# Two transformer layers on eight cores: the table lookup's wide select in one instruction, the expert router in small groups over heads 1 to 8, and packed lookup columns in 15 chunks

## The chip, the cores and the metric

One Trainium2 chip, all 8 of its cores. The metric is the device time of one execution in microseconds (us), taken on the slowest core. The engines of a core are TensorE (PE in the profile, with PEld for its weight loads), VectorE (DVE), ScalarE (ACT), GpSimd (POOL) and SyncE (SP), which issues most transfers.

## What is computed

Two layers, each with attention and a feed-forward part that meet in a gate, on `x` of 4 sequences x 512 positions x 256:

```
for each layer:
    xn = layernorm(x)
    s  = attention(xn)          # 16 heads, causal; layer 0 and 1 differ in their projections
    g  = silu(ffn(xn))
    x  = x + s * g

layer 0 ffn: 7 routed experts + 1 shared one; the router takes logits = xn @ Wr + br, picks the two
             largest of logits + gate_bias, and weighs the experts by a softmax over those two logits
layer 1 ffn: weights come from a table of 16 floats: w = lut[idx], idx int32 of 0..15
             gate, up: 688 x 256;  down: 256 x 688
             out = (silu(x @ gate.T) * (x @ up.T)) @ down.T
```

## The kernel before

Two cores share a sequence. Both compute layer 0 for all 512 positions; in layer 1 each takes two of the four query tiles of 128. Every product runs as three passes of a split into a high and a low part (`matmul3`). The stages follow one another with a barrier of all engines between: layer 0's heads (`heads(..., 0)`), the experts (`experts`), the stage between the layers (`between`), layer 1's heads (`heads(..., 1)`), and the end (`finish`: layer 1's feed-forward and both output projections).

Each engine runs its own queue in the order in which the code is written; there is no scheduler. The heads go in pairs (`p`, `e`): h = 2p + e. For one head TensorE makes the scores (L852), VectorE takes row maxima (`maxes`, L1020, `hd_negmax`), ScalarE takes the exponential (`exps`, L938), TensorE turns the probabilities (L873), ScalarE copies them (L947), and TensorE multiplies by the values (L881). In the even head of a pair the queries and keys of the next pair are projected and rotated (`turns`: VectorE L1005, L1006, L1008, and in layer 0 the sums on GpSimd, L1107; in layer 1 the sums on VectorE too, L1014). In the odd head of layer 0 VectorE writes the low parts of the next weights (`folds.vector`, L394 to L400).

**The table lookup** (names `all_lut_*`) makes layer 1's feed-forward weights, 16 chunks of 288 columns each, beside the other work of the stages:

- `lut_prepare` (VectorE): a byte copy of the indices (L278), bit 0 (L279), and four masks (L285): bits 1 to 3, and one that marks the padding.
- `lut_leaves` (GpSimd, L294; in layer 1 four of eight on ScalarE, L303): eight products, each of which resolves bit 0.
- `lut_select` (VectorE, L318): three levels of predicated copies, 8 to 4 to 2 to 1. The first, wide level (4 x 288 per partition) is two instructions of 576; then one of 576 and one of 288.
- `lut_high` (ScalarE, L329) and `lut_low` (GpSimd, L337): the split; the leaves of the next chunk wait for the latter, as there is one leaf buffer.

`chunk_of` says which pair, or which expert, carries which chunk: chunk 0 at the start, 1 to 5 in layer 0's heads, 6 to 8 beside the experts, 9 between the layers, 10 to 15 in layer 1's heads. After a chunk's leaves, the wide level stands in layer 0 in the next pair's `turns`, between queries and keys; beside the experts at the end of the next expert's turn; in layer 1 its first half stands at the head of `turns`, and its second half after `maxes(h, 1)`.

**The router** (names `hd_route*`, class `Router`) is a chain of 29 tiny VectorE instructions (128 x 4 to 128 x 32), each of which waits for the one before. It is placed behind the last `maxes` of heads 0 (8 instructions), 1 (6), 2 (7) and 5 (8).

## Time and profile before

| | us |
|---|---|
| median of 3 runs | 424.85 (423.82 to 426.55) |
| the profiled execution: its time | 424.79 |
| its span on core 5, the slowest | 423.0 |
| spans of the eight cores | 418.8 to 423.0 |

| engine | busy us | share of the span |
|---|---|---|
| PE | 338.7 | 80% |
| DVE | 298.2 | 70% |
| ACT | 224.3 | 53% |
| POOL | 176.5 | 42% |

All rows are of core 5, from one execution. Start times count from the start of its span. A busy share is an average over stages of which each has its own limit. The part of the time that lies outside the span is 424.79 - 423.0 = 1.8 us. "idle before <- X" after a row is time in which the engine stood idle ahead of it, and what ended that. Where rows of equal instructions follow one another, they are merged, with xN. L12 is line 12 of the kernel before; in the kernel after, lines are numbered some 4 lower or 2 to 8 lower.

### The profile page before, as it was taken

The page shows a single profiled execution, that of the slowest core. Times are in us where ns is not written, and L with a number is a line of the kernel's source. Part 1 is how long each engine was busy: PE and PEld are TensorE (multiplying, and loading weights), DVE is VectorE, ACT ScalarE, POOL GpSimd, SP SyncE. Part 2 cuts the span into 40 slices and gives each one's busy share as a digit, 9 for nine tenths or more (in the row PEclk, how much of TensorE's full clock was granted, in tenths as well). Part 3 has the DMA queues.
Part 4 walks back from the last instruction along what each step waited for, and adds up shares of the span by engine and source line. Part 5 has one row for each costly group of instructions (what it writes and reads, how often), then busy time and mean ns, then how long its engine had stood idle before and what let it go on. Part 6 is the DMA issues. An engine that isn't in the chain of part 4 may idle for free. (4 is left out here: it accounts for less than half of the span.)

```text
span 423.0 us, 5950 instructions; the slowest of 8 cores (418.8 to 423.0 us)
## 1 busy us (share of the span) xinstructions
PE 338.7 (80%) x1772; PEld 240.2 (57%) x1772; DVE 298.2 (70%) x639; ACT 224.3 (53%) x570; POOL 176.5 (42%) x202
## 2 busy tenths in 40 slices
PE   5776959989889777999996978597778866667795
PEld 3553636556566443777774746465556544444595
DVE  2778885998888882029989888599546787777231
ACT  2733545665855654346272725344627666776430
POOL 1085234568778831429595941313002222324100
PEclk9989799999899979899999998778969999998899
DMA  7521003304331110414628150045000101000000
GB/s 198 142 64 44 19 2 101 88 3 102 83 107 40 41 35 6 134 68 149 222 78 239 40 187 7 2 121 191 2 0 7 34 17 30 13 24 17 11 1 25
DMA packets 17128, 28.48 MB, mean 67 GB/s; under 512 B 3172, under 2 KB 9664, under 8 KB 16968
## 3 DMA queue, kind: packets, MB, share of 16 engines
q1 hardware_dynamic: 15080, 26.04, 20.7%
q10 hardware_dynamic: 2016, 2.07, 1.8%
q8 instruction: 14, 0.23, 0.2%
q14 instruction: 18, 0.15, 0.1%
HBM read 27.78 MB, written 0.32 MB: 66 GB/s over the span
## 5 line engine op out<-in xcount | busy, mean ns | idle before, releaser
L294 POOL TENSOR_SCALAR all_lut_leaf<-all_lut_bit,all_lut_steps,all_lut_table 128x288 f32<-128x288 int32 x104 | 65.3, 642 | 47.7 <-DVE all_lut_bits L285 47.0
L938 ACT ACTIVATE hd_probs<-hd_s_ps,hd_negmax 128x128 f32<-128x128 f32 (+2 forms) x96 | 51.7, 544 | 58.2 <-DVE hd_negmax L1020 57.7
L318 DVE COPY_PREDICATED all_lut_leaf<-all_lut_bits,all_lut_leaf 128x576 f32<-128x576 uint8 x64 | 59.2, 944 | 17.4 <-ACT all_lut_leaf L303 10.8
L873 PE MATMUL hd_t_ps<-all_identity,hd_probs 128*128 128x128 f32 x256 | 41.7, 288 | 12.9 <-ACT hd_probsT L947 12.6
L1020 DVE TENSOR_REDUCE hd_negmax<-hd_s_ps 128x1 f32<-128x128 f32 (+2 forms) x96 | 44.6, 500 | 8.7 <-PE hd_s_ps L854 5.9
L873 PEld LDWEIGHTS hd_t_ps<-all_identity,hd_probs 128*128 128x128 f32 x256 | 30.0, 147 | 28.2 <-issue 22.1
L337 POOL TENSOR_TENSOR all_lut_weights_lo<-all_lut_leaf,all_lut_weights_hi 128x288 fp32r<-128x288 f32 x16 | 13.3, 833 | 71.0 <-ACT all_lut_weights_hi L329 71.0
L947 ACT ACTIVATE hd_probsT<-hd_t_ps 128x128 f32<-128x128 f32 (+1 forms) x64 | 25.4, 432 | 22.3 <-PE hd_t_ps L873 22.3
L852 PE MATMUL hd_s_ps<-at0i_KE,hd_QE 128*128 128x128 f32 (+3 forms) x64 | 27.3, 541 | 6.1 <-ACT hd_probs L938 3.2
L1111 POOL TENSOR_TENSOR head_outputs<-head_outputs_unsplit,head_outputs 128x512 fp32r<-128x512 f32 (+1 forms) x14 | 15.0, 1072 | 23.0 <-ACT head_outputs L953 22.7
L852 PE MATMUL hd_s_ps<-at0i_KO,hd_QO 128*128 128x128 f32 (+3 forms) x64 | 22.1, 455 | 2.6 <-ACT hd_probs L938 2.6
L1342 DVE SCALAR_TENSOR_TENSOR moe_UL<-moe_up_ps,moe_b_up,moe_UH 128x512 fp32r<-128x512 f32 x16 | 11.2, 741 | 18.4 <-ACT moe_UH L1294 18.4
L852 PE MATMUL hd_s_ps<-at_KE,hd_QE 128*128 128x256 f32 (+1 forms) x32 | 14.1, 523 | 11.8 <-ACT hd_probs L938 9.6
L881 PE MATMUL hd_o_ps<-hd_probsT,at0i_V 128*64 128x512 f32 (+3 forms) x128 | 21.1, 477 | 1.4 <-ACT hd_probsT L947 1.4
L852 PE MATMUL hd_s_ps<-at_KO,hd_QO 128*128 128x256 f32 (+1 forms) x32 | 14.8, 548 | 9.1 <-ACT hd_probs L938 9.1
L1307 ACT ACTIVATE moe_GH<-moe_G 128x512 fp32r<-128x512 f32 x16 | 9.6, 634 | 21.3 <-DVE moe_G L1366 21.3
L1107 POOL TENSOR_TENSOR hd_QE<-all_gate,hd_RS 64x512 f32<-64x512 f32 x7 | 11.0, 1568 | 20.2 <-DVE hd_RS L1008 19.4
L938 ACT ACTIVATION_READ_ACCUMULATOR hd_probs<-hd_s_ps,hd_negmax 128x1 f32 x96 | 19.1, 199 | 0.0
L78 PE MATMUL moe_down_ps<-moe_GH,moe_hi_down 128*128 128x512 f32 x32 | 13.0, 406 | 6.8 <-DVE moe_GL L1371 6.8
L852 PEld LDWEIGHTS hd_s_ps<-at0i_KE,hd_QE 128*128 128x128 f32 x64 | 13.1, 243 | 9.2 <-issue 7.8
L881 PEld LDWEIGHTS hd_o_ps<-hd_probsT,at0i_V 128*64 128x64 f32 x128 | 9.1, 147 | 14.1 <-issue 11.1
L1212 POOL TENSOR_TENSOR moe_lo_up<-at_moe_raw_up,moe_hi_up 128x512 fp32r<-128x512 f32 x8 | 10.3, 1283 | 15.9 <-ACT moe_hi_up L1288 15.9
(315 smaller groups left out, 980.8 us busy)
## 6 DMA issues: line engine op xcount, KB each, us to landing
weights_to_fold<-in_fold SPq DMA_DIRECT2D x8, 640.0 KB, 4.8
at0i_stage_fold<-in_fold SPq DMA_DIRECT2D x8, 448.0 KB, 5.1
...
```

Source lines behind the costliest of these rows:

```text
L78: nc.tensor.matmul(out, w_hi, x_hi, start=first, stop=False)
L294: nc.gpsimd.tensor_scalar(g["leaf"][:, i, :], g["bit0"][:], g["steps"][:, i:i + 1], g["table"][:, 2 * i:2 * i + 1], ALU.mult, ALU.add).the ...
L318: nc.vector.copy_predicated(at[:, part, 0, :], mask, at[:, part, gap, :]).then_inc(lut.level_done, 1)
L337: nc.gpsimd.tensor_tensor(g["LL"][:, cols], g["leaf"][:, 0, :], plain(g["LH"][:, cols]), ALU.subtract).then_inc(lut.lo, 1)
L852: nc.tensor.matmul(out, q[:, p % 2, i * P:(i + 1) * P], kk[:, p % st.kbuf, 0:SEES[i] * P], start=True, stop=False)
L873: mm = nc.tensor.transpose(t_ps[i % 2][:, j * P:(j + 1) * P], PR[:, h % BACK, starts[i] + j, :], ident[:])
L881: mm = nc.tensor.matmul(o_ps[e * LAT:(e + 1) * LAT, FIRST[j] * P:NQ], st.V[:, j, :], PT[:, e, j, FIRST[j] * P:NQ], start=j == 0, stop=j == ...
L938: nc.scalar.activation(PR[:, h % BACK, starts[i]:starts[i + 1], :], score(h, i).rearrange("p (j n) -> p j n", j=SEES[i]), ACT.Exp, bias=NM ...
L947: nc.scalar.activation(PT[:, h % 2, 0:SEES[i], i * P:(i + 1) * P], t_ps[i % 2][:, 0:SEES[i] * P].rearrange("p (j n) -> p j n", j=SEES[i]), ...
L1020: nc.vector.tensor_reduce(NM[:, h % BACK, i:i + 1], score(h, i), AX.X, ALU.max, negate=True).then_inc(s.max_done, 1)
L1111: nc.gpsimd.tensor_tensor(st.outs.lo[:, p, :], scaled(p), plain(st.outs.hi[:, p, :]), ALU.subtract).then_inc(s.o_lo, 1)
L1342: ins = V.scalar_tensor_tensor(out=UL[:, e % 2, m, :], in0=ups[e % 2][:, m, :], scalar=b_up[:, e, m:m + 1], in1=plain(UH[:, e % 2, m, :]), ...
```

## The change

1. **Wide select.** In layer 1's heads, beside the experts, and for the last chunk of layer 0's heads the first level is one instruction of 4 x 288. In layer 1 it stands as a whole after `maxes(h, 1)`; nothing of it is left ahead of `turns`. Elsewhere in layer 0's heads it stays in two pieces, where it was.
2. **Router.** Its 29 instructions are the same, in six groups ahead of the weight split (odd heads) or of `turns` (even heads): the highest value in heads 1 and 3 (`vector_highest`: 4 and 2 instructions), the pick in heads 2 and 4 (4 each), the two logits in head 5 (7), the probabilities in head 8 (8). ScalarE's two exponentials go from head 3 to head 6.
3. **Packed columns.** 688 columns in place of 768 leave 4288 of 4320 columns in use: 15 chunks of 288. The chunk between the layers is gone (its preparation, leaves, selects, split). The padding is 0 and is not masked: the fourth mask of every chunk and the zeroing copy (L322) go. `finish` computes on 48 partitions in its last tile of 688.

```diff
-LUT_COLS = 2 * DC * INTER_PAD + IT * D
-LUT_CHUNKS = 16
+LUT_CHUNKS = 15
+LUT_CHUNK = 288
+LUT_USED = 2 * DC * INTER + IT * D
+LUT_PREPARED = 5
-SELECTS = ((1, slice(0, 2)), (1, slice(2, 4)), (2, slice(0, 2)), (3, slice(0, 1)))
+FIRST_WHOLE, FIRST_LEFT, FIRST_RIGHT = (1, slice(0, 4)), (1, slice(0, 2)), (1, slice(2, 4))
+FIRST_LEVEL, FIRST_PIECES, LATER_LEVELS = (FIRST_WHOLE,), (FIRST_LEFT, FIRST_RIGHT), ((2, slice(0, 2)), (3, slice(0, 1)))
-LUT_START, LUT_HEADS0, LUT_EXPERTS, LUT_BETWEEN, LUT_HEADS1 = 0, range(1, 6), range(6, 9), 9, range(10, 16)
+LUT_START, LUT_HEADS0, LUT_EXPERTS, LUT_HEADS1 = 0, range(1, 6), range(6, 9), range(9, 15)
...
@@ lut_prepare
-    for bit in (1, 2, 3, 0):
-        if bit == 0:
-            dve.wait_ge(lut.bits_done, 6 * chunk + 5)
-        every = sum((1 << bit if bit else LUT) << (8 * i) for i in range(WORD))
+    for bit in range(1, LUT_BITS):
+        every = sum((1 << bit) << (8 * i) for i in range(WORD))
...
@@ lut_select
-    for step in steps:
-        level, part = SELECTS[step]
-        pairs, gap = LUT_HALF >> level, 1 << (level - 1)
+    for level, part in steps:
+        pairs, gap, width = LUT_HALF >> level, 1 << (level - 1), part.stop - part.start
...
-    if chunk == LUT_CHUNKS - 1 and count - 1 in steps:
-
-        dve.wait_ge(lut.level_done, count * LUT_CHUNKS)
-        nc.vector.copy_predicated(leaf[:, 0, LUT_CHUNK - D:], bits[:, 0, LUT_CHUNK - D:], g["zero"][:].to_broadcast([P, D])).then_inc(lut.zeroed, 1)
...
@@ heads, ScalarE
-                if h == 3 and layer == 0:
+                if h == 6 and layer == 0:
                     router.scalar(nc, act)
@@ heads, VectorE
             def turns(p):
 
-                if layer == 1 and p - 2 in chunk_of:
-                    lut_select(nc, dve, g, lut, chunk_of[p - 2], FIRST_HALF)
                 for i, kind in enumerate(KINDS_ROPED):
                     if kind == "key" and p - 2 in chunk_of:
-                        lut_select(nc, dve, g, lut, chunk_of[p - 2], FIRST_LEVEL)
+                        lut_select(nc, dve, g, lut, chunk_of[p - 2], FIRST_PIECES)
...
                 if h >= 1:
                     (normalise if h - 1 >= HEADS - 2 else invert)(h - 1)
+                if layer == 0:
+                    if h in (1, 3):
+                        router.vector_highest(nc, dve, h // 2)
+                    if h in (2, 4):
+                        router.vector_pick(nc, dve, h // 2 - 1)
+                    if h == 5:
+                        router.vector_logits(nc, dve)
+                    if h == 8:
+                        router.vector_probs(nc, dve)
                 if e == 1 and p >= 2:
                     out_scaled(p - 2)
...
                 maxes(h, TILES - 1)
-                if layer == 0:
-                    if h < 2:
-                        router.vector_pick(nc, dve, h)
-                    if h == 2:
-                        router.vector_logits(nc, dve)
-                    if h == 5:
-                        router.vector_probs(nc, dve)
-                if e == 0 and p - 1 in chunk_of:
-                    placed = () if p + 1 == PAIRS else (FIRST_LEVEL if layer == 0 else FIRST_HALF)
-                    if len(placed) < len(FIRST_LEVEL):
-                        lut_select(nc, dve, g, lut, chunk_of[p - 1], FIRST_LEVEL[len(placed):])
+                if e == 0 and p - 1 in chunk_of and (layer == 1 or p + 1 == PAIRS):
+                    lut_select(nc, dve, g, lut, chunk_of[p - 1], FIRST_LEVEL)
...
@@ between: lut_high, lut_prepare, lut_select, lut_leaves and lut_low of LUT_BETWEEN are taken out
...
@@ finish
+    rows = lambda m: min(P, INTER - m * P)
...
-                        mm = matmul3(nc, gu_ps[m % 3][:, which, :], LH[:, cols], LL[:, cols], XH[:, c, :], XL[:, c, :],
+                        mm = matmul3(nc, gu_ps[m % 3][0:rows(m), which, :], LH[:, cols], LL[:, cols], XH[:, c, :], XL[:, c, :],
```

VectorE's queue in one pair of layer 1's heads, from the odd head's row maxima to the even head's, before (the first COPY_PREDICATED is the first half of the wide level, the second its second half):

```order
L1020 TENSOR_REDUCE hd_negmax<-hd_s_ps 128x1 x2
L1027 RECIPROCAL hd_inv_sums<-hd_sums 128x2
L318 COPY_PREDICATED all_lut_leaf<-all_lut_bits,all_lut_leaf 128x2x288
L1005 TENSOR_TENSOR hd_RS<-hd_pj_ps,loaded_ahead 128x256
L1006 TENSOR_TENSOR all_gate<-hd_pj_ps,loaded_ahead 128x256
L1008 STREAM_SHUFFLE hd_RS<-hd_RS 128x256
L1014 TENSOR_TENSOR hd_QE<-all_gate,hd_RS 64x256
L1014 TENSOR_TENSOR hd_QO<-all_gate,hd_RS 64x256
L1020 TENSOR_REDUCE hd_negmax<-hd_s_ps 128x1
L318 COPY_PREDICATED all_lut_leaf<-all_lut_bits,all_lut_leaf 128x2x288
L1020 TENSOR_REDUCE hd_negmax<-hd_s_ps 128x1
```

and of the change:

```order
L1016 TENSOR_REDUCE hd_negmax<-hd_s_ps 128x1 x2
L1023 RECIPROCAL hd_inv_sums<-hd_sums 128x2
L1001 TENSOR_TENSOR hd_RS<-hd_pj_ps,loaded_ahead 128x256
L1002 TENSOR_TENSOR all_gate<-hd_pj_ps,loaded_ahead 128x256
L1004 STREAM_SHUFFLE hd_RS<-hd_RS 128x256
L1010 TENSOR_TENSOR hd_QE<-all_gate,hd_RS 64x256
L1010 TENSOR_TENSOR hd_QO<-all_gate,hd_RS 64x256
L1016 TENSOR_REDUCE hd_negmax<-hd_s_ps 128x1
L317 COPY_PREDICATED all_lut_leaf<-all_lut_bits,all_lut_leaf 128x4x288
L1016 TENSOR_REDUCE hd_negmax<-hd_s_ps 128x1
```

The half that stood ahead of the rotation (`hd_RS`) is gone from there, and the whole level stands between the two row maxima of the even and the odd head.

VectorE's queue in layer 0 from head 0's last row maxima to head 1's weight split, before (`hd_route` and `hd_route_row` are the router's tiles):

```order
L1020 TENSOR_REDUCE hd_negmax<-hd_s_ps 128x1
L664 MEMSET hd_route 128x32
L665 TENSOR_TENSOR hd_route<-at_moe_logits,at_moe_b_select 128x4x7
L666 TENSOR_REDUCE hd_route_row<-hd_route 128x4
L667 TENSOR_TENSOR hd_route<-hd_route,hd_route_row 128x32
L668 TENSOR_TENSOR hd_route<-hd_route,at_moe_lane 128x32
L669 TENSOR_REDUCE hd_route_row<-hd_route 128x4
L670 TENSOR_TENSOR hd_route<-hd_route,hd_route_row 128x32
L671 SCALAR_TENSOR_TENSOR hd_route<-hd_route 128x32
L1020 TENSOR_REDUCE hd_negmax<-hd_s_ps 128x1 x3
L1027 RECIPROCAL hd_inv_sums<-hd_sums 128x4
L394 TENSOR_TENSOR at0i_w_latent_lo<-hd_fold_ps,at0i_w_latent_hi 128x128
```

and of the change:

```order
L1016 TENSOR_REDUCE hd_negmax<-hd_s_ps 128x1 x4
L1023 RECIPROCAL hd_inv_sums<-hd_sums 128x4
L656 MEMSET hd_route 128x32
L657 TENSOR_TENSOR hd_route<-at_moe_logits,at_moe_b_select 128x4x7
L658 TENSOR_REDUCE hd_route_row<-hd_route 128x4
L659 TENSOR_TENSOR hd_route<-hd_route,hd_route_row 128x32
L387 TENSOR_TENSOR at0i_w_latent_lo<-hd_fold_ps,at0i_w_latent_hi 128x128
L390 TENSOR_TENSOR folded_50<-hd_fold_ps,folded_50 128x256
L393 TENSOR_TENSOR at0i_plain_lo<-at0i_stage_plain,at0i_plain_hi 128x384
L1016 TENSOR_REDUCE hd_negmax<-hd_s_ps 128x1 x4
L1023 RECIPROCAL hd_inv_sums<-hd_sums 128x4
L666 TENSOR_TENSOR hd_route<-hd_route,at_moe_lane 128x32
```

Eight router instructions stood between head 0's last row maxima and head 1's first three; now the four are one run (x4), and the first four router instructions follow the reciprocal, ahead of the split.

VectorE's queue beside the experts, the turn in which a chunk's leaves end, before:

```order
L1342 SCALAR_TENSOR_TENSOR moe_UL<-moe_up_ps,moe_b_up,moe_UH 128x512 x2
L1366 TENSOR_TENSOR moe_G<-moe_UP,all_gate 128x512 x2
L1357 SCALAR_TENSOR_TENSOR moe_UP<-moe_up_ps,moe_b_up,moe_prob_b 128x512 x2
L1371 TENSOR_TENSOR moe_GL<-moe_G,moe_GH 128x512 x2
L318 COPY_PREDICATED all_lut_leaf<-all_lut_bits,all_lut_leaf 128x2x288 x2
```

and of the change:

```order
L1338 SCALAR_TENSOR_TENSOR moe_UL<-moe_up_ps,moe_b_up,moe_UH 128x512 x2
L1362 TENSOR_TENSOR moe_G<-moe_UP,all_gate 128x512 x2
L1353 SCALAR_TENSOR_TENSOR moe_UP<-moe_up_ps,moe_b_up,moe_prob_b 128x512 x2
L1367 TENSOR_TENSOR moe_GL<-moe_G,moe_GH 128x512 x2
L317 COPY_PREDICATED all_lut_leaf<-all_lut_bits,all_lut_leaf 128x4x288
```

The select of the wide level, two instructions in a row before (x2), is one of 4 x 288 at the same place.

## Rows read from the trace of the kernel before

**Rows 1.** Stretches: us; busy (x) of PE, PEld, DVE, ACT, POOL; PEclk, DMA, GB/s.

```profile
84.37:148.69 64.32, 56.98 (x318) 36.39 (x318) 55.41 (x124) 41.46 (x130) 50.55 (x57) 0.97 0.24 62
...
197.68:252.36 54.68, 46.63 (x191) 35.23 (x192) 51.73 (x64) 24.14 (x43) 39.94 (x35) 1.00 0.47 149
...
325.45:381.48 56.03, 41.44 (x282) 27.94 (x280) 42.98 (x116) 38.73 (x104) 17.86 (x29) 1.00 0.08 24
```

**Rows 2.** Waits in total: engine, line, waited for; us, times, longest.

```profile
DVE all_lut_leaf L318 <- ACT all_lut_leaf L303: 10.8, 6, 1.9
```

**Rows 3.** Timeline of layer 1's heads, VectorE: start, duration, engine, line; idle before.

```profile
340.03 0.80 DVE L318 COPY_PREDICATED all_lut_leaf<-all_lut_bits,all_lut_leaf 128x576 f32<-128x576 uint8 x1 [1.90 <-ACT all_lut_leaf L303]
...
346.66 1.13 DVE L285 TENSOR_SCALAR all_lut_bits<-all_lut_bits 128x72 int32<-128x72 int32 x4
...
347.71 1.01 DVE L1020 TENSOR_REDUCE hd_negmax<-hd_s_ps 128x1 f32<-128x512 f32 x2
...
349.23 0.17 DVE L1027 RECIPROCAL hd_inv_sums<-hd_sums 128x2 f32<-128x2 f32 x1 [0.51 <-ACT hd_probs L938]
...
351.30 0.80 DVE L318 COPY_PREDICATED all_lut_leaf<-all_lut_bits,all_lut_leaf 128x576 f32<-128x576 uint8 x1 [1.90 <-ACT all_lut_leaf L303]
...
385.08 1.49 DVE L318 COPY_PREDICATED all_lut_leaf<-all_lut_bits,all_lut_leaf 128x576 f32<-128x576 uint8 x2 [1.30 <-ACT all_lut_leaf L303]
```

**Rows 4.** The same stretch on ScalarE.

```profile
349.10 2.17 ACT L303 ACTIVATE all_lut_leaf<-all_lut_bit,all_lut_table,all_lut_steps 128x288 f32<-128x288 int32 x4
...
354.99 0.69 ACT L938 ACTIVATE hd_probs<-hd_s_ps,hd_negmax 128x512 f32<-128x512 f32 x1 [1.41 <-DVE hd_negmax L1020]
```

**Rows 5.** Layer 0, heads 0 to 6, VectorE: router, row maxima, weight split, turned queries.

```profile
37.01 0.09 DVE L664 MEMSET hd_route<- 128x32 f32 x1
...
40.63 1.09 DVE L1020 TENSOR_REDUCE hd_negmax<-hd_s_ps 128x1 f32<-128x128 f32 x3
...
42.97 0.29 DVE L394 TENSOR_TENSOR at0i_w_latent_lo<-hd_fold_ps,at0i_w_latent_hi 128x128 fp32r<-128x128 f32 x1 [1.16 <-ACT at0i_w_latent_hi L385]
...
44.73 0.17 DVE L666 TENSOR_REDUCE hd_route_row<-hd_route 128x4 f32<-128x32 f32 x1
...
46.06 1.09 DVE L1020 TENSOR_REDUCE hd_negmax<-hd_s_ps 128x1 f32<-128x128 f32 x3
...
54.95 0.90 DVE L676 TENSOR_TENSOR hd_route<-hd_route,at_moe_logits 128x32 f32<-128x32 f32 x1
...
57.79 1.07 DVE L1020 TENSOR_REDUCE hd_negmax<-hd_s_ps 128x1 f32<-128x128 f32 x3
...
64.30 0.62 DVE L1020 TENSOR_REDUCE hd_negmax<-hd_s_ps 128x1 f32<-128x128 f32 x2 [1.13 <-PE hd_s_ps L854]
...
71.04 0.69 DVE L1005 TENSOR_TENSOR hd_RS<-hd_fold_ps,at0i_sin 128x512 f32<-128x512 f32 x1 [2.23 <-PE hd_fold_ps L80]
...
78.71 0.34 DVE L686 TENSOR_TENSOR hd_route_row<-hd_route_row 128x4 f32<-128x4 f32 x1
...
81.48 1.09 DVE L1020 TENSOR_REDUCE hd_negmax<-hd_s_ps 128x1 f32<-128x128 f32 x3
```

**Rows 6.** Layer 0, TensorE ahead of head 2's scores.

```profile
42.35 0.76 PE L852 MATMUL hd_s_ps<-at0i_KE,hd_QE 128*128 128x128 f32 x2 [3.24 <-ACT hd_probs L938]
```

**Rows 7.** Layer 0, head 8: the wide select on VectorE.

```profile
100.61 2.58 DVE L318 COPY_PREDICATED all_lut_leaf<-all_lut_bits,all_lut_leaf 128x576 f32<-128x576 uint8 x2 [1.19 <-POOL all_lut_leaf L294]
```

**Rows 8.** Beside the experts, VectorE.

```profile
218.96 3.70 DVE L318 COPY_PREDICATED all_lut_leaf<-all_lut_bits,all_lut_leaf 128x576 f32<-128x576 uint8 x2 [0.97 <-POOL all_lut_leaf L294]
...
245.15 2.29 DVE L1366 TENSOR_TENSOR moe_G<-moe_UP,all_gate 128x512 f32<-128x512 f32 x2
```

**Rows 9.** Beside the experts, GpSimd's weight subtraction in those microseconds.

```profile
220.15 1.84 POOL L1212 TENSOR_TENSOR moe_lo_gate<-at_moe_raw_gate,moe_hi_gate 128x512 fp32r<-128x512 f32 x1
```

**Rows 10.** Between the layers, VectorE: the normalisation that follows the chunk's selects.

```profile
281.14 1.29 DVE L445 TENSOR_TENSOR all_gate<-all_gate,be_rstd 128x512 f32<-128x512 f32 x2 [0.35 <-ACT be_rstd L464]
```

**Rows 11.** Layer 1, head 15, VectorE: the zeroing of the padding.

```profile
389.79 0.50 DVE L322 COPY_PREDICATED_SCALAR all_lut_leaf<-all_lut_bits,all_zero 128x256 f32 x1
```

76 lines of the change are left out of this document (37 added, 39 removed).

## The prediction

> **What bounds the kernel now.** I read the stretches first [rows 1]: a stage's limit is the engine whose busy time comes near the stretch, and where none does, it is a loop of waits. Beside the experts VectorE is busy 51.73 of 54.68 us: whatever leaves its queue there shortens the stage. In layer 0's steady heads TensorE (56.98) and VectorE (55.41 of 64.32) are both at 86 to 89%. In layer 1's heads nobody is: VectorE 42.98, TensorE 41.44, ScalarE 38.73 of 56.03. So I read the waits [rows 2], then the timeline of one pair [rows 3, 4]. The end (layer 1's feed-forward) is TensorE's, and its matmuls keep their number and moving size. The sum is made against the profiled execution, 424.8 (span 423.0 and 1.8 outside it), which agrees with the median of 424.85.
>
> **Layer 1's heads: -9.7.** VectorE waits 1.90 for ScalarE's leaves at the head of each pair's turn, 10.8 us in 6 waits [rows 2, 3]; pairs follow one another every 11.27 us (340.03 to 351.30). The leaves are issued at 349.10 and take 2.17 [rows 4], so they end at 351.27, when the select starts. Behind that wait stand the turned queries, the even head's maxima, and through them the exponential, for which ScalarE waits 1.41 [rows 4]. It is a loop: ScalarE waits for VectorE, which waited for ScalarE. After the change the queries go first and the select comes after `maxes(h, 1)`, over 2 us later, when the leaves are long done. Per pair:
> - The even head's maxima come earlier by the wait and the half select, 1.90 + 0.80 = 2.7.
> - The odd head's maxima stand behind the whole level in place of a half. Two halves in a row took 1.49 (385.08), a half 0.80 [rows 3], so one instruction takes about 1.4: +0.6. Left 2.1.
> - The fourth mask goes, 1.13 / 4 = 0.28 of the odd head's queue (346.66) [rows 3]: -0.3. Left 2.4.
> - ScalarE can't follow by all of it. Its slack in a pair is the 1.41 and smaller gaps, and leaves, exponentials and copies keep their order. VectorE's wait of 0.51 for an exponential ahead of the reciprocal [rows 3] grows as VectorE comes early. I give back 0.5 to 0.6: 1.8 to 1.87, the period 9.4.
>
> Five periods give 9.0 to 9.1; the first fourth mask, ahead of them, gives 0.2 and the last chunk's zeroing copy, 0.50 on VectorE's path [rows 11], the rest: 9.7. Bounds: only the 1.41 is won each time, 5 x 1.41 = 7.0; or all of 2.4 and both single ones, 12.8. What limits next is ScalarE's chain: busy 38.73 of 56.03 is 7.8 per pair of 11.27, and TensorE's 8.3, both under 9.4.
>
> **Layer 0's heads: -7.4.** The router costs VectorE's queue four pieces [rows 5]: 37.01 to 40.63 (3.62), 44.73 to 46.06 (1.33), 54.95 to 57.79 (2.84) and 78.71 to 81.48 (2.77), together 10.56. Each stands ahead of the next head's maxima, hence of an exponential and of TensorE, which waits 3.24 for one at 42.35 [rows 6]. In the new places, group by group:
> - Head 1 (4 instructions): ahead of the weight split, where VectorE now waits 1.16 for ScalarE (42.97) [rows 5]. About 2.0 of work in a hole of 1.16: 0.85 stays.
> - Head 2 (4 instructions, 0.9): in a hole of about that size, 0.
> - Head 3 (2): 0.3. Head 4 (4): the queries behind them waited 2.23 for TensorE (71.04) [rows 5], 0. If TensorE comes earlier this hole shrinks; without it they cost 1.
> - Head 5 (7): at the price of that piece now, one of them taking 0.90 (54.95) [rows 5], 2.0 less a gap of 0.4: 1.6.
> - Head 8 (8): 2.77 now; it stands ahead of `turns`, in which the select waits 1.19 for the leaves [rows 7]. 2.77 - 1.19 - 0.2 = 1.4.
>
> Of 10.56 this leaves 4.15, a gain of 6.4. Besides, VectorE's wait of 1.13 for late scores (64.30) [rows 5] and some 0.5 of its kind are the echo of TensorE's hole of 3.24, and go: 1.6. From head 6 on a pair is held by the leaf chain (selects, ScalarE's copy, GpSimd's low part, eight leaves, wide select, which is why it waits 1.19), which takes back some 0.6. 6.4 + 1.6 - 0.6 = 7.4. Bounds: 4 (no echo, head 4's cover gone, leaf chain 2) and 9. The fourth mask is worth 0 there, as VectorE waits for the leaves behind it; the wide level stays in two pieces; the whole one of the last chunk saves 0.1 at most.
>
> **Experts: -2.1.** Two halves take 3.70, 1.85 each [rows 8], where a half without company takes 0.80 [rows 3]: in the same microseconds GpSimd's subtraction takes 1.84 [rows 9]. The two engines take turns by whole instructions, so each half waits out one of GpSimd's, 1.05. The merged level waits once: 1.4 + 1.05 = 2.45 against 3.70 would be 1.2; the products behind it meet GpSimd one instruction sooner, and I take 1.05. Three chunks; at the third GpSimd has only a few operations left, which will collide anyway, while the products end at the same time (245.15, 2.29) [rows 8]: 0. Together 2.1. The fourth mask lies in a wait for ScalarE's high part, 0. Bounds: 0 and 3.6 (three of 1.2).
> The Trainium skill ("SBUF — State Buffer", section "SBUF: two separate sides") says that the port VectorE and GpSimd share is locked for the whole of an instruction and blocks the other fully; the 1.85 beside the 0.80 agrees. By the same rule one instruction of 4 x 288 shuts GpSimd out twice as long, which speaks against the change, though GpSimd has room there.
> The Trainium skill ("VectorE: DVE Perf Modes", section "Rules for kernel authors") says not to fuse chained operations for speed, as each drains regardless, but to keep their count low. By it the merging itself would save the fixed part of one instruction, some 0.1 each, and the experts would give 0.3 and the kernel 407.4.
>
> **Between the layers: 0.** VectorE's selects of the missing chunk stood ahead of a normalisation that still waited 0.35 for ScalarE (281.14) [rows 10]: they were covered by the chain of means on TensorE, and without them that wait grows. Uncovered, they would give at most the 2 us or so that three selects of this size take. Start and `finish`: 0.
>
> **Sum:** 424.8 - 9.7 - 7.4 - 2.1 = 405.6.
>
> **The rivals.**
> - *ScalarE's order holds layer 1* (0.15). The loop is cut, but the exponentials stand behind leaves and copies in ScalarE's queue, and TensorE's 41.44 [rows 1] leaves little. For: the 1.41 is the only large idle time of ScalarE in a pair. Against: 7.8 busy of 11.27. Half the gain, 4.85: 410.5.
> - *Half of the router stays exposed* (0.12). The groups run while GpSimd sums turned keys; contended instructions took 0.90 (54.95) where the mean of the first eight is 3.62 / 8 = 0.45 [rows 5]. The early gain of 7.4 halves: 409.3.
> - *Slower: the router now delays TensorE* (0.03). The groups stand ahead of the weight split and of the queries, and TensorE waits for both. If each of the 29 took a contended price of 1.1 (the one of 0.90 and a little more), they would hold 32 us in place of 10.56, all on the way to a matmul: +21, less 9.7 and 2.1, gives 434. It decides from a mean near (10.56 + 11.8) / 29 = 0.77 per instruction. Against: now the mean is 0.36, and the holes of 1.16 and 2.23 lie in the new places.
> - *Off the path* (0.04). TensorE is busy 80% of the span, and takes up what VectorE gives: within 1%. Against: the loop of 1.90 and 1.41, in which TensorE waits too.
> - *More than forecast* (0.08). The whole 2.4 per pair and the upper ends in layer 0: 400.
>
> The forecast itself, 402 to 409, has 0.58. The range has to reach down past 400 and up past 410.5, with the two partial rivals together near 413: 399 to 413. A measurement of this kernel can tell about 1% from no change, so faster means under 420.6 and slower over 429.1. All but the third and fourth rival lie under the first: 0.93, 0.04, 0.03.
>
> **What the changed kernel's profile would show.** Layer 1: no wait of VectorE for the leaves, the wide select of about 1.4 after the even head's second maxima, periods near 9.4, and heads over some 10 us sooner. If the periods stay above 10.3, the first rival holds; then ScalarE should show no idle time before the even head's exponential. Layer 0: no hole of 3 us on TensorE after head 1's scores, router pieces of 2 us or less in heads 1 to 4, and those of heads 5 and 8 as waits of TensorE; the wait for the leaves in head 8 gone. Experts: a select of 2.4 to 2.7 at the first two chunks, and the stage 2 us shorter; if it takes 3 or more, or if the products behind it grow by as much, the gain there is nought. Between the layers: the stage as long as before, with a longer wait for ScalarE at the normalisation. The forecast is wrong most easily in the remainders in heads 1 to 8, which rest on small holes, and in what ScalarE takes back in layer 1.

## The result: a ratio of 0.940, with more gained than was forecast

| | us |
|---|---|
| before, median | 425.6 (423.82 to 426.55, 4 runs) |
| after, median | 402.74 (399.11 to 404.1, 4 runs) |
| ratio | 0.940, 95% interval 0.934 to 0.946 |
| forecast | 405.6, range 399 to 413 |

The median of after contains two slow runs, 403.86 and 404.1, in which one die ran at a lower granted clock; the ratio leaves them out and compares 401.62, 399.11 and a fifth run of 398.97 with the kernel before. So the gain by the ratio is some 25 us, where 19.2 was forecast.

The profiled execution of the changed kernel took 401.62. Its cores, from the first to the last instruction, with their mean granted clock:

```profile
core 0: 399.8 us, clock 0.889
core 1: 399.7 us, clock 0.893
core 2: 391.4 us, clock 0.960
...
core 5: 393.2 us, clock 0.956
```

Cores 0 and 1 lost granted clock and are the slowest, the others end at 391 to 397. The rows of before are of core 5 at 0.931. I set core 5 of after (0.956) beside it, and core 0 beside core 0 where the clock matters. The stretches between the same instructions, in us (heads: first to last row maxima; experts: first product `moe_G` to last `moe_GL`):

| stretch | core 5 before, after | core 0 before, after | forecast of the difference |
|---|---|---|---|
| layer 0's heads | 126.0, 116.4 | 127.0, 116.5 | -7.4 |
| to the first expert product | 37.7, 32.7 | 35.2, 36.0 | 0 |
| experts | 70.2, 68.5 | 70.2, 68.4 | -2.1 |
| between the layers | 48.4, 47.1 | 47.5, 48.4 | 0 |
| layer 1's heads | 78.5, 66.8 | 78.2, 68.7 | -9.7 |
| after them | 32.8, 32.2 | 32.2, 33.0 | 0 |

Core 5 is 29.8 us shorter, core 0 is 19.0, and the kernel ends with its slowest. Of core 5's 29.8, 5.0 lie ahead of the experts, where the forecast had nothing: its granted clock there was 0.89 before and 1.00 after. That part is luck; core 0, at 0.91 both times, is 0.8 longer there.

Three stretches of core 5 after, in the columns of [rows 1]: three pairs of layer 0's steady heads, the experts from the first wide select on, and five pairs of layer 1's heads:

```profile
90.83:139.34 48.51, 42.58 (x235) 26.73 (x234) 39.69 (x88) 29.81 (x93) 38.17 (x43) 0.96 0.22 59
183.60:235.10 51.50, 46.55 (x188) 35.84 (x188) 46.93 (x58) 24.27 (x42) 41.83 (x36) 0.97 0.55 151
307.50:352.80 45.30, 40.14 (x276) 27.81 (x277) 39.44 (x107) 38.71 (x106) 19.74 (x29) 1.00 0.11 29
```

Three steady pairs of layer 0 take 48.5, that is 16.2 each, and before four took 64.3, 16.1 each [rows 1]: nothing was won there. Head 8's select waits no more (90.83 below; 1.19 in [rows 7]), but the next one waits 1.89 (107.10, shown with the experiments). Layer 1's five pairs took 56.0 and take 45.3, 10.7 less; VectorE's busy time fell by 3.5 (42.98 to 39.44), ScalarE's not at all: most of what went is waiting. One pair of it, VectorE and then ScalarE (start, duration, engine, line; idle before), which answers to [rows 3, 4]:

```profile
343.52 0.40 DVE L285 TENSOR_SCALAR all_lut_bits<-all_lut_bits 128x72 int32<-128x72 int32 x3
343.84 0.68 DVE L1016 TENSOR_REDUCE hd_negmax<-hd_s_ps 128x1 f32<-128x512 f32 x1
...
345.44 0.42 DVE L1001 TENSOR_TENSOR hd_RS<-hd_pj_ps,loaded_ahead 128x256 f32<-128x256 f32 x1
...
348.29 1.45 DVE L317 COPY_PREDICATED all_lut_leaf<-all_lut_bits,all_lut_leaf 128x1152 f32<-128x1152 uint8 x1
352.80 1.01 DVE L1016 TENSOR_REDUCE hd_negmax<-hd_s_ps 128x1 f32<-128x512 f32 x2
```

```profile
344.55 0.69 ACT L936 ACTIVATE hd_probs<-hd_s_ps,hd_negmax 128x512 f32<-128x512 f32 x1 [0.88 <-DVE hd_negmax L1016]
...
345.23 2.17 ACT L303 ACTIVATE all_lut_leaf<-all_lut_bit,all_lut_table,all_lut_steps 128x288 f32<-128x288 int32 x4
```

ScalarE's leaves (2.17 from 345.23) end at 347.40, and the wide select comes at 348.29, in one instruction of 1.45: no wait. ScalarE's wait for the maxima is 0.88 where it was 1.41. The odd maxima follow one another every 8.96 (343.84 to 352.80), where they took 11.27 [rows 3]. The forecast was 9.4.

Layer 0's first heads, VectorE, which answers to [rows 5]; the first and last router instruction of head 1 and the split behind them, head 3's split, head 4's queries, head 5's first router instruction and its split, and the wide select of heads 6 and 8:

```profile
38.11 0.09 DVE L656 MEMSET hd_route<- 128x32 f32 x1
...
38.67 1.09 DVE L659 TENSOR_TENSOR hd_route<-hd_route,hd_route_row 128x32 f32<-128x32 f32 x1
39.80 0.29 DVE L387 TENSOR_TENSOR at0i_w_latent_lo<-hd_fold_ps,at0i_w_latent_hi 128x128 fp32r<-128x128 f32 x1
...
52.60 0.29 DVE L387 TENSOR_TENSOR at0i_w_latent_lo<-hd_fold_ps,at0i_w_latent_hi 128x128 fp32r<-128x128 f32 x1 [0.27 <-ACT at0i_w_latent_hi L378]
...
61.79 0.69 DVE L1001 TENSOR_TENSOR hd_RS<-hd_fold_ps,at0i_sin 128x512 f32<-128x512 f32 x1 [2.17 <-PE hd_fold_ps L83]
...
65.61 0.88 DVE L674 TENSOR_TENSOR hd_route<-hd_route,at_moe_logits 128x32 f32<-128x32 f32 x1
...
68.14 0.28 DVE L387 TENSOR_TENSOR at0i_w_latent_lo<-hd_fold_ps,at0i_w_latent_hi 128x128 fp32r<-128x128 f32 x1
...
74.48 2.61 DVE L317 COPY_PREDICATED all_lut_leaf<-all_lut_bits,all_lut_leaf 128x576 f32<-128x576 uint8 x2 [0.77 <-POOL all_lut_leaf L294]
...
90.83 2.57 DVE L317 COPY_PREDICATED all_lut_leaf<-all_lut_bits,all_lut_leaf 128x576 f32<-128x576 uint8 x2
```

```profile
39.81 0.46 PE L850 MATMUL hd_s_ps<-at0i_KE,hd_QE 128*128 128x128 f32 x2 [0.69 <-issue]
```

From the first maxima to the wide select of head 6 it took 29.38 to 84.37 before, 55.0 us, and takes 29.47 to 74.48 now, 45.0: all of the gain in layer 0 lies in these heads. TensorE's hole of 3.24 ahead of head 2 [rows 6] is 0.69. In its place is a clock that stays up. TensorE's busy time and granted clock up to head 6's select, from the end of the hole before, and in all of that stretch after:

```profile
42.35:84.37 42.02, 36.20 (x177) 23.25 (x178) 33.28 (x86) 24.03 (x77) 16.30 (x17) 0.89 0.20 53
```

```profile
29.47:74.48 45.01, 40.67 (x213) 25.42 (x213) 38.81 (x101) 28.83 (x92) 24.04 (x26) 0.99 0.20 58
```

The granted clock was 0.89 there, and is 0.99. Over all of layer 0's heads TensorE is busy 106.8 before and 101.6 after, for the same matmuls.

### The profile page after: what moved, and what is told of

Read it like the earlier page. It is cut to its first block and busy times, and to the rows that moved or that the text cites. A ratio compares the mean times of both kernels' runs of the same rounds, so it can differ in the third digit from the quotient of the medians.

```text
span 399.8 us, 5904 instructions; the slowest of 8 cores (391.4 to 399.8 us)
## 1 busy us (share of the span) xinstructions
PE 342.0 (86%) x1772; PEld 244.9 (61%) x1772; DVE 280.4 (70%) x603; ACT 223.5 (56%) x569; POOL 177.0 (44%) x192
## 5 line engine op out<-in xcount | busy, mean ns | idle before, releaser
L294 POOL TENSOR_SCALAR all_lut_leaf<-all_lut_bit,all_lut_steps,all_lut_table 128x288 f32<-128x288 int32 x96 | 60.2, 642 | 38.4 <-DVE all_lut_bits L285 35.6
L317 DVE COPY_PREDICATED all_lut_leaf<-all_lut_bits,all_lut_leaf 128x576 f32<-128x576 uint8 (+2 forms) x50 | 52.1, 1053 | 8.8 <-POOL all_lut_leaf L294 5.1
L330 POOL TENSOR_TENSOR all_lut_weights_lo<-all_lut_leaf,all_lut_weights_hi 128x288 fp32r<-128x288 f32 x15 | 12.3, 822 | 45.1 <-ACT all_lut_weights_hi L322 45.1
L1107 POOL TENSOR_TENSOR head_outputs<-head_outputs_unsplit,head_outputs 128x512 fp32r<-128x512 f32 (+1 forms) x14 | 19.6, 1399 | 18.6 <-ACT head_outputs L951 18.3
L850 PE MATMUL hd_s_ps<-at0i_KE,hd_QE 128*128 128x128 f32 (+3 forms) x64 | 23.3, 474 | 3.6 <-POOL at0i_KO L1103 2.9
L850 PE MATMUL hd_s_ps<-at_KE,hd_QE 128*128 128x256 f32 (+1 forms) x32 | 16.8, 613 | 2.5 <-DVE hd_QO L1010 2.3
L81 PE MATMUL moe_down_ps<-moe_GH,moe_hi_down 128*128 128x512 f32 x32 | 14.4, 450 | 4.7 <-DVE moe_GL L1367 4.7
L1208 POOL TENSOR_TENSOR moe_lo_up<-at_moe_raw_up,moe_hi_up 128x512 fp32r<-128x512 f32 x8 | 11.2, 1399 | 15.9 <-ACT moe_hi_up L1284 15.9
L945 ACT ACTIVATE probsT<-hd_t_ps 128x256 f32<-128x256 f32 (+1 forms) x32 | 14.7, 481 | 4.7 <-PE hd_t_ps L871 4.4
L1362 DVE TENSOR_TENSOR moe_G<-moe_UP,all_gate 128x512 f32<-128x512 f32 x16 | 16.9, 1097 | 0.1
```

Source lines behind the costliest of these rows:

```text
L81: nc.tensor.matmul(out, w_hi, x_hi, start=first, stop=False)
L294: nc.gpsimd.tensor_scalar(g["leaf"][:, i, :], g["bit0"][:], g["steps"][:, i:i + 1], g["table"][:, 2 * i:2 * i + 1], ALU.mult, ALU.add).the ...
L317: nc.vector.copy_predicated(at[:, part, 0, :], mask, at[:, part, gap, :]).then_inc(lut.level_done, width // 2 if level == 1 else 1)
L330: nc.gpsimd.tensor_tensor(g["LL"][:, cols], g["leaf"][:, 0, :], plain(g["LH"][:, cols]), ALU.subtract).then_inc(lut.lo, 1)
L850: nc.tensor.matmul(out, q[:, p % 2, i * P:(i + 1) * P], kk[:, p % st.kbuf, 0:SEES[i] * P], start=True, stop=False)
L945: nc.scalar.activation(PT[:, h % 2, 0:SEES[i], i * P:(i + 1) * P], t_ps[i % 2][:, 0:SEES[i] * P].rearrange("p (j n) -> p j n", j=SEES[i]), ...
```

## The experiments

Ratios are to the kernel before, timed on the same chip beside the others. On the four chips used it took 425 to 428, so kernels timed on different chips are compared by ratio, and stages by their stretches in the traces. Rows are of core 5 where no other is named.

**The select's place in layer 1, alone.**

```diff
 def turns(p):
-                if layer == 1 and p - 2 in chunk_of:
-                    lut_select(nc, dve, g, lut, chunk_of[p - 2], FIRST_HALF)
...
-                    placed = () if p + 1 == PAIRS else (FIRST_LEVEL if layer == 0 else FIRST_HALF)
+                    placed = () if p + 1 == PAIRS or layer == 1 else FIRST_LEVEL
```

> The kernel before with one edit: in layer 1's heads both halves of the wide select stand after the even head's second row maxima, still as two instructions; router, masks and 16 chunks as before. Theory (the wait for ScalarE's leaves was the cost): the waits of 1.9 at the head of a pair are gone, the period goes from 11.27 to 9.3 or 9.4, five periods give 9.4 to 9.8 and the kernel comes out near 0.977 of before. Rival A (the gain needs the single instruction and the missing mask): period 10.2 or more, ratio 0.988. Rival B (ScalarE's order takes the gain back): the same ratio as rival A, but without idle time of ScalarE before the even head's exponential.

Measured: ratio 0.981 (0.972 to 0.990). On core 5 (mean granted clock 0.946) layer 1's heads take 71.1 in place of 78.5. The period is not as even as before or after: on this core the pairs from the second on take 8.5, 9.1, 9.7, 9.7, 10.1 and 9.2. I take the two of 9.7 as the steady one, 9.68 (339.11 to 348.79):

```profile
339.11 1.01 DVE L1018 TENSOR_REDUCE hd_negmax<-hd_s_ps 128x1 f32<-128x512 f32 x2
...
347.75 1.12 DVE L285 TENSOR_SCALAR all_lut_bits<-all_lut_bits 128x72 int32<-128x72 int32 x4
348.79 1.01 DVE L1018 TENSOR_REDUCE hd_negmax<-hd_s_ps 128x1 f32<-128x512 f32 x2
```

The wait was worth 11.27 - 9.68 = 1.59 per pair; the forecast's steps without the mask come to 2.1 less 0.5 to 0.6, which is 1.5 to 1.6. The period is above the 9.3 to 9.4 expected here and under the rivals' 10.2, and the heads give 7.4 where 9.4 to 9.8 were expected. That leaves 0.7 per pair for the rest of the change.

**The router, alone.**

```diff
-                    if h < 2:
-                        router.vector_pick(nc, dve, h)
...
+                    if h in (1, 3):
+                        router.vector_highest(nc, dve, h // 2)
+                    if h in (2, 4):
+                        router.vector_pick(nc, dve, h // 2 - 1)
...
```

> The kernel before with one edit: the router in its six groups over heads 1 to 8 (ScalarE's exponentials in head 6); selects, masks and chunks as before. Theory (the router stood in the way of the next head's row maxima, and the hole on TensorE that this made cost granted clock as well): layer 0's heads shorter by 8.5 to 10, TensorE's idle time of 3.24 ahead of head 2 gone, its granted clock over the heads up from 0.93 to about 0.98 and its busy time down by 5 or more for the same matmuls; ratio near 0.978. Rival (only the forecast's own term, without an echo in the clock): 6 us shorter, clock as before, ratio 0.986.

Measured: ratio 0.976 (0.972 to 0.981). Layer 0's heads take 118.4 on core 5 and 118.6 on core 0, 7.5 and 8.4 less; the experts (70.2) and layer 1's heads (78.2 and 78.5) keep their length.

```profile
29.20:147.64 118.44, 103.36 (x549) 65.37 (x548) 103.18 (x245) 73.06 (x232) 75.72 (x83) 0.96 0.21 56
```

The clock over the heads is 0.96 (before 0.93) and TensorE is busy 103.4 (before 106.8), so an echo is there, but at 3.4 smaller than the 5 expected. **The router put back into the changed kernel** is the same test from the other end:

```diff
-                    if h in (1, 3):
-                        router.vector_highest(nc, dve, h // 2)
...
+                    if h < 2:
+                        router.vector_pick(nc, dve, h)
...
```

> The changed kernel with the router in its old places (heads 0, 1, 2 and 5). Theory (the parts of the change add up, and the packed masks help layer 0 a little once the router is out of the way): layer 0's heads back from 116.5 to 125.5 or 126.5, all other stages as in the changed kernel, ratio to the kernel before about 0.962. Rival (the parts overlap): layer 0's heads only to 122, ratio 0.952.

Measured: ratio 0.963 (0.960 to 0.967); layer 0's heads take 125.2 to 127.5 over the eight cores. The other stages stay (layer 1's heads 66.2 to 66.7, the experts 68.4 or 68.5). So the parts add up, and the grouping of the router is worth 7.5 to 8.4 alone and some 10 with the rest of the change in place.

**The packing, alone**: 15 chunks, three masks, no zeroing copy, selects and router as before.

```diff
-    for bit in (1, 2, 3, 0):
-        if bit == 0:
-            dve.wait_ge(lut.bits_done, 6 * chunk + 5)
+    for bit in range(1, LUT_BITS):
...
-            lut_select(nc, dve, g, lut, LUT_BETWEEN)
```

> The kernel before with one part of the change: 15 packed chunks without the fourth mask, the zeroing copy and the chunk between the layers; selects in the pieces and at the places of before, router as before. Theory: 0.28 in each of six odd heads of layer 1 and 0.5 at the end, nothing in layer 0, beside the experts and between the layers: 2 us, ratio 0.995. Rival A (the chunk between the layers was on the path): another 2 us from that stage, 0.990. Rival B (masks are covered in layer 1 too): 0, ratio 1.0.

Measured: ratio 0.979 (0.975 to 0.983), 9 us where the theory had 2 and the highest rival 4. Layer 1's heads take 73.4 (core 5): the period is 10.54, and four masks of 1.13 [rows 3] are three of 0.40. The fourth was worth 0.73, not the quarter of the row that the forecast took, 0.28. Why is the next question. And the stage between the layers takes 44.6 to 46.5 over the eight cores (granted clock 0.84 to 0.92), against 47.5 to 48.9 (0.81 to 0.89): rival A had that.

**What the fourth mask cost.** Before, it wrote in place and waited for the third. Two kernels tell the wait from something else.

```diff
+    dve.wait_ge(lut.bits_done, LUT_PREPARED * chunk + 5)
+    nc.vector.tensor_scalar(words[:, 0, :], words[:, 0, :], ...)
```

> The changed kernel with the fourth mask put back as it was: it writes in place over what the three others read, and so waits for the third of them on a semaphore. The three masks alone took about 0.4 us, four took 1.13. Theory (the fourth costs its wait for the third, 0.7 in all, not a quarter of four): layer 1's period goes from 8.97 to 9.6 or 9.7, its heads are 3.5 to 4.5 longer, and layer 0's up to 2. Rival (the forecast's quarter of the row): period 9.25, heads 1.5 longer.

```diff
+    nc.vector.tensor_scalar(spare, words[:, 0, :], ...)
```

> The changed kernel with a fourth mask of the same size that writes to a tile of its own and waits for nothing behind the first copy. Theory (the wait was the cost): the fourth adds about 0.1 like each of the others, period 9.05 to 9.1, layer 1's heads 0.5 longer. Rival (any fourth instruction costs 0.7): as with the wait, 9.6 or more.

Measured: with the wait 0.943 (0.939 to 0.947), without it 0.947 (0.941 to 0.952). From one even head's first maxima to the next, the last five pairs of core 5 take 9.67 on average with the wait and 9.75 without it, where the changed kernel takes 9.06; layer 1's heads take 69.8 to 70.2 and 68.5 to 70.3. My theory fell: the fourth instruction takes 0.8 without any wait. VectorE's masks and GpSimd in the same microsecond, without the wait:

```profile
343.64 0.40 DVE L285 TENSOR_SCALAR all_lut_bits<-all_lut_bits 128x72 int32<-128x72 int32 x3
...
343.96 0.81 DVE L287 TENSOR_SCALAR all_lut_spare<-all_lut_bits 128x72 int32<-128x72 int32 x1
```

```profile
343.88 0.83 POOL L332 TENSOR_TENSOR all_lut_weights_lo<-all_lut_leaf,all_lut_weights_hi 128x288 fp32r<-128x288 f32 x1 [2.31 <-ACT all_lut_weights_hi L324]
```

GpSimd's subtraction (`lut_low`) starts at 343.88, 0.08 ahead of the fourth mask, and takes 0.83; the mask, 0.19 where GpSimd is idle, takes 0.81. It was so before (POOL 346.89 in the row below, inside the masks of 346.66 [rows 3]); in the changed kernel the last of the three masks (0.19, so from 343.73) starts just ahead of the subtraction and keeps its time:

```profile
346.89 0.83 POOL L337 TENSOR_TENSOR all_lut_weights_lo<-all_lut_leaf,all_lut_weights_hi 128x288 fp32r<-128x288 f32 x1 [4.53 <-ACT all_lut_weights_hi L329]
```

```profile
343.75 0.82 POOL L330 TENSOR_TENSOR all_lut_weights_lo<-all_lut_leaf,all_lut_weights_hi 128x288 fp32r<-128x288 f32 x1 [2.42 <-ACT all_lut_weights_hi L322]
```

Behind the masks come row maxima out of PSUM, and they run beside GpSimd at their usual 0.68.

The kernel without the wait shows the price of meeting within itself. On cores 0, 1, 2, 3 and 6 some of its fourth masks take 0.80 and some 0.19. From one even head's first maxima to the next, a steady pair with a long one takes 9.67 to 9.69, and with a short one 9.06 to 9.09: the meeting costs 0.6. Which engine goes first can't always be read from the starts. At one of the short masks of core 3 the subtraction starts 0.09 ahead and is yet the one that takes longer:

```profile
346.50 0.19 DVE L287 TENSOR_SCALAR all_lut_spare<-all_lut_bits 128x72 int32<-128x72 int32 x1
```

```profile
346.41 0.94 POOL L332 TENSOR_TENSOR all_lut_weights_lo<-all_lut_leaf,all_lut_weights_hi 128x288 fp32r<-128x288 f32 x1 [2.67 <-ACT all_lut_weights_hi L324]
```

**The same instruction where GpSimd is idle** is the other test; it reads a constant tile:

```diff
+                    if p in chunk_of and chunk_of[p] != LUT_START:
+                        nc.vector.tensor_scalar(spare, ident, ...)
                     if p - 1 in chunk_of:
                         lut_select(nc, dve, g, lut, chunk_of[p - 1], LATER_LEVELS)
```

> The changed kernel with one more instruction of a mask's size and kind per chunk, as before, but ahead of the later levels of the select, where GpSimd is idle in layer 1; it reads a constant tile and writes one of its own. Put behind the three masks it had taken 0.80, with or without a wait, in the microsecond of GpSimd's subtraction for the previous chunk. Theory (the fourth mask collided with that subtraction, and the collision is what it costs): here it takes 0.2, layer 1's period is 9.05 to 9.2. Rival (a fourth instruction in the queue costs 0.7 wherever it stands): 9.6 or more.

Measured: it takes 0.19, the period is 9.06 or 9.07, layer 1's heads 67.1; ratio 0.937 (0.935 to 0.940). Core 1:

```profile
338.50 1.01 DVE L1016 TENSOR_REDUCE hd_negmax<-hd_s_ps 128x1 f32<-128x512 f32 x2
...
345.50 0.19 DVE L1068 TENSOR_SCALAR all_lut_spare<-all_identity 128x72 int32<-128x72 int32 x1
...
347.57 1.01 DVE L1016 TENSOR_REDUCE hd_negmax<-hd_s_ps 128x1 f32<-128x512 f32 x2
```

A fourth instruction costs 0.1 of the period; the collision costs the other 0.6 (9.68 against 9.07 in the pairs above). What was removed with the mask is a place in the queue that ran into GpSimd.

**One instruction or two**, first beside the experts alone, then in layer 1 as well.

```diff
-                    lut_select(nc, dve, g, lut, chunk_of[e - 1], FIRST_LEVEL)
+                    lut_select(nc, dve, g, lut, chunk_of[e - 1], FIRST_PIECES)
```

> The changed kernel with one part undone: beside the experts the wide select is two instructions again. Theory (VectorE and GpSimd take turns by whole instructions, so that a second instruction waits for one more of GpSimd's): the two take 3.6 to 3.7 in place of 2.45, and the expert stage is longer by 1.7 to 2.1, ratio to the kernel before 0.945 where the changed one has 0.940. Rival (only the fixed part of an instruction was saved): the stage 0.3 longer.

```diff
-                    lut_select(nc, dve, g, lut, chunk_of[p - 1], FIRST_LEVEL)
+                    lut_select(nc, dve, g, lut, chunk_of[p - 1], FIRST_PIECES)
```

> The changed kernel with the wide select as two instructions everywhere, beside the experts and in layer 1, at the changed kernel's places. Theory (in layer 1 the place of the select is what counts, beside the experts the number of instructions): layer 1's period 9.0 to 9.1 and its heads at most 0.5 longer; the expert stage 2.3 longer, as with the experts' pieces alone. Rival (one instruction counts in layer 1 too): period 9.3 or more.

Measured: 0.940 (0.935 to 0.945) and 0.939 (0.937 to 0.941); as whole kernels neither can be told from the changed one. By stretches they can: the experts take 70.7 to 70.8 on every core of both, against 68.4 or 68.5 of the changed kernel, 2.3 longer. Layer 1's period stays at 8.97 with two instructions, its heads at 66.7: there the place is all. The changed kernel's select beside the experts and the GpSimd instructions beside it, then the two halves of the kernel with two:

```profile
203.96 2.50 DVE L317 COPY_PREDICATED all_lut_leaf<-all_lut_bits,all_lut_leaf 128x1152 f32<-128x1152 uint8 x1 [1.02 <-issue]
```

```profile
203.84 1.30 POOL L1208 TENSOR_TENSOR moe_lo_up<-at_moe_raw_up,moe_hi_up 128x512 fp32r<-128x512 f32 x1
205.09 2.48 POOL L1208 TENSOR_TENSOR moe_lo_gate<-at_moe_raw_gate,moe_hi_gate 128x512 fp32r<-128x512 f32 x1
```

```profile
229.02 3.70 DVE L317 COPY_PREDICATED all_lut_leaf<-all_lut_bits,all_lut_leaf 128x576 f32<-128x576 uint8 x2 [0.97 <-POOL all_lut_leaf L294]
```

One instruction of 2.50 stands against two of 1.85 (3.70, as in [rows 8]). The next chunk's select comes 1.1 sooner after each of the first two, and after the third the products end 0.1 sooner: 2.3. With one, it is GpSimd's next subtraction that waits (2.48, where a half held one up to 1.84 [rows 9]).

**Whole in layer 0 too.** The change leaves the two pieces there.

```diff
-                        lut_select(nc, dve, g, lut, chunk_of[p - 2], FIRST_PIECES)
+                        lut_select(nc, dve, g, lut, chunk_of[p - 2], FIRST_LEVEL)
```

> The changed kernel with the wide select as one instruction in layer 0's heads too. Theory (as beside the experts: it waits for GpSimd once, not twice; and the pairs are held by the leaf chain, in which the select stands): 2.45 in place of 2.59 and the heads 0.5 to 1 shorter. Rival (one instruction holds the port longer and keeps GpSimd's sums back, behind which TensorE's scores wait): heads 1 us longer or more.

Measured: ratio 0.928 (0.925 to 0.930), 394.46, faster than the changed kernel (its interval begins at 0.934). Layer 0's heads take 113.2 to 114.4 (changed kernel 116.4 to 118.4 over its eight cores). The expected step was wrong in the good direction: one wait for GpSimd in place of two was expected, 2.45, and there is none. The whole select takes 1.48, and the halves took 2.59. VectorE and GpSimd in head 10, whole, and then the changed kernel:

```profile
105.34 1.48 DVE L317 COPY_PREDICATED all_lut_leaf<-all_lut_bits,all_lut_leaf 128x1152 f32<-128x1152 uint8 x1 [1.96 <-issue]
```

```profile
105.51 2.41 POOL L1103 TENSOR_TENSOR hd_QE<-all_gate,hd_RS 64x512 f32<-64x512 f32 x1 [0.26 <-POOL all_lut_leaf L294]
```

```profile
107.10 2.59 DVE L317 COPY_PREDICATED all_lut_leaf<-all_lut_bits,all_lut_leaf 128x576 f32<-128x576 uint8 x2 [1.89 <-POOL all_lut_leaf L294]
```

```profile
107.32 1.70 POOL L1103 TENSOR_TENSOR hd_QE<-all_gate,hd_RS 64x512 f32<-64x512 f32 x1 [0.26 <-POOL all_lut_leaf L294]
```

The select starts 0.2 ahead of GpSimd's sum. Whole, it runs through at 1.48 and the sum waits (2.41); in halves the first runs and the sum gets in between, and the second half waits for it. VectorE saves 1.1 per pair; the pair itself goes from 16.3 to 15.9, since the leaves behind GpSimd's sums come little sooner and VectorE's wait for them is 1.96 (1.89 before).

**The leaves.** In layer 1 six of eight on GpSimd, to free ScalarE (`POOL_LEAVES = LUT_HALF - 2 * layer`):

> The changed kernel with six of a chunk's eight leaves on GpSimd in layer 1 and two on ScalarE, in place of four and four. Theory (ScalarE's queue limits the pair now, and its leaves stand ahead of the next queries): ScalarE is freed of 1.08 per pair, the period goes from 8.97 to 8.2 to 8.6. Rival (GpSimd's leaves collide with VectorE's rotation, or end behind the place of the wide select): 8.9 to 9.3.

Measured: 0.947 (0.944 to 0.949), slower than the changed kernel's 0.940 at the edge of the intervals, and clearly slower than the 0.937 of the kernel with the early mask, timed beside it. Period 9.24 to 9.28 (339.10 to 348.34), heads 68.6: the rival. GpSimd's leaves now reach into VectorE's rotation, of which one more sum takes 0.69 in place of 0.42, and GpSimd's output sum, which in the changed kernel starts behind the wide select and takes 1.25, now starts 0.12 ahead of it, keeps its 0.72, and the select takes 1.91 in place of 1.45:

```profile
343.86 1.91 DVE L317 COPY_PREDICATED all_lut_leaf<-all_lut_bits,all_lut_leaf 128x1152 f32<-128x1152 uint8 x1
```

```profile
343.74 0.72 POOL L1107 TENSOR_TENSOR head_outputs<-head_outputs_unsplit,head_outputs 128x256 fp32r<-128x256 f32 x1
```

So freeing ScalarE won nothing here, because VectorE paid for it; whether ScalarE's leaves would limit the pair without that is not shown. Then in layer 0 two of eight on ScalarE, with the whole select:

```diff
-    POOL_LEAVES = LUT_HALF - 4 * layer
+    POOL_LEAVES = (6, 4)[layer]
...
-                if e == 1 and p in chunk_of and POOL_LEAVES < LUT_HALF:
+                if e == 1 and p in chunk_of and chunk_of[p] != LUT_START:
                     lut_leaves_scalar(nc, act, g, lut, chunk_of[p], range(POOL_LEAVES, LUT_HALF))
```

> The changed kernel with the wide select whole in layer 0's heads, and there two of a chunk's eight leaves on ScalarE in place of GpSimd. With the whole select alone VectorE waits 1.96 at two of its five turns for GpSimd's leaves, in pairs of 15.9. Theory (layer 0's steady pairs are held by the leaf chain, as the prediction said): the chain is shorter by two leaves of 0.56, the waits fall below 1 and layer 0's heads are 2 to 4 us shorter than with the whole select alone (113.2 to 114.4). Rival (other work has the same length: TensorE's and ScalarE's queue): the wait shrinks, the pairs stay near 15.9 and the heads within 1 us; or ScalarE's leaves ahead of the next queries make them longer.

Measured: ratio 0.925 (0.921 to 0.930), the lowest, though not told from the whole select alone. Layer 0's heads 109.3 to 110.5, 3 to 4 shorter; the waits for the leaves are 0.83 and 0.84 and the pairs 14.8:

```profile
103.90 1.48 DVE L317 COPY_PREDICATED all_lut_leaf<-all_lut_bits,all_lut_leaf 128x1152 f32<-128x1152 uint8 x1 [0.83 <-issue]
...
118.71 1.48 DVE L317 COPY_PREDICATED all_lut_leaf<-all_lut_bits,all_lut_leaf 128x1152 f32<-128x1152 uint8 x1 [0.84 <-issue]
```

So layer 0's steady pairs were held by the leaf chain. Against the other kernel the time doesn't show all of that, since its cores 0 and 1 ran at a granted clock of 0.89 in the profiled run and ended 3 to 8 us behind the rest.

## Why the prediction was right, and where its terms were not

The time lies in the range, but low in it: the median is 3 us under the forecast, and the three runs from which the ratio is taken are 4.0, 6.5 and 6.6 under, at the range's lower end of 399. Both large terms came by the mechanism that was forecast, and each was larger. By its own steps:

- *Layer 1, the wait:* right. 1.5 to 1.6 per pair was forecast and 1.59 measured with the place alone, in the steady ones of its pairs. ScalarE's idle time ahead of the exponential shrank from 1.41 to 0.88, so its queue isn't full. What limits next was named as ScalarE's chain; the rows show TensorE, VectorE and ScalarE busy 40.1, 39.4 and 38.7 of 45.3, none of them clearly first.
- *Layer 1, the fourth mask:* the mis-sized term. The step divided a row of four equal instructions by four (0.28). The row hides one of 0.69 among three of 0.19, and the collision that makes it so long. Measured 0.73 alone and 0.71 on top of the place (9.68 to 8.97). 1.59 + 0.73 = 2.32 against a measured 11.27 - 8.97 = 2.30: the two add up, and the heads of core 5 give 11.7 in place of 9.7. On core 0, at a granted clock of 0.79, they give 9.5: there the forecast's size came for another reason.
- *Layer 0, the router:* the sum is near, -7.5 to -8.4 alone for -7.4; in the changed kernel -9.6 to -10.5, over the bound of 9 that was given. Head 1's four hold the queue 1.7 (38.11 to 39.80), 1.09 of it in one contended instruction, and the split's wait of 1.16 is gone, as forecast; head 4's cover held (2.17 at 61.79); head 5's seven hold it 1.9 (from 65.61), near the 2.0 of the step, which is luck: the piece that the step names took 2.84 (54.95 to 57.79 [rows 5]), and it gives no reason for the 2.0; head 8's pair is 0.1 longer on core 5 and 0.9 on core 0, where 1.4 was forecast. The echo was named as a wait of 1.6; the rows show it as granted clock too. How much of the last 1 to 2 us is clock and how much the other edits is not settled.
- *Experts:* -1.7 or -1.8 for -2.1. Merging is worth 2.3; without the mask the stage with two halves took 0.5 longer than before (70.7 against 70.2), which I had at nought. The 0.5 lies ahead of the first select, which waits 0.97 for the leaves where it waited 0.41; with the waiting mask put back into the changed kernel the stage is 67.9 to 68.0, and with the one that doesn't wait 68.4 to 68.6. Why is open. The Trainium skill ("VectorE: DVE Perf Modes", section "Rules for kernel authors") would have had 0.3 for the merging; here, beside GpSimd, the measurement decides against it, and in layer 1, where two instructions cost the period nothing, the rule and the measurement agree.
- *"The whole one saves 0.1 at most" in layer 0:* wrong as a reading of what a whole select there could do. It held for the last chunk (2.46 for 2.55), but the steady pairs' selects save 1.1 and the heads 2.3 on core 5.
- *Between the layers, 0:* wrong by 2, hidden in the clock. At the same granted clock, 0.89, the stage takes 47.3 (router alone, core 5) and 47.5 with the chunk, and 45.1 (leaves in layer 0, core 2) and 45.3 without. Core 0 of before, and core 5 of the kernel with the whole select in layer 0:

```profile
260.97:308.43 47.46, 32.91 (x187) 25.48 (x186) 32.30 (x76) 22.07 (x50) 9.06 (x11) 0.89 0.23 70
```

```profile
245.50:290.75 45.25, 32.43 (x187) 24.78 (x186) 28.09 (x67) 21.70 (x49) 2.63 (x2) 0.89 0.23 71
```

 The step took its cover from core 5, where TensorE ran at half clock for most of 271 to 280 and VectorE therefore waited behind the selects too (0.35 at 281.14 [rows 10]). On core 0 of before, and on five others, there is no such wait, and the selects were on the path: the normalisation starts 16.57 after the stage's start, and 15.49 in the kernel without them. That is 1.1 of the 2.2; where the rest went is open. In the changed kernel's run core 2, at 0.89, takes 45.2; core 5 shows 1.3 of it (48.4 to 47.1, at 0.81 both times), and core 0 fell from 0.89 to 0.71 and shows none.
- *The rivals:* "more than forecast" (0.08) came rather than the forecast itself. It had the whole 2.4 per pair, the upper ends in layer 0 and 400; measured were 2.3 per pair, 9.6 to 10.5 in layer 0, and 399 to 401.6 in the runs of the ratio. By the median of 402.74 the time is still just inside the 402 to 409 that had 0.58. Its step, ScalarE giving nothing back, is not what happened, though: ScalarE took back its 0.5, and the fourth mask gave 0.73 in place of 0.28. The first rival's sign, no idle time on ScalarE before the exponential, is absent (0.88).
- *Two sums of it are off:* five periods of 1.8 to 1.87 are 9.0 to 9.35, not 9.1, and the two partial rivals together come to 414, not 413, which is outside the range. Neither moves the forecast.
